# Capsule passes 2 and 3: VectorE sums a pair's exponentials ahead of its second product and inverts them ahead of its logits

**Profile.** How to read it: one execution, slowest core, us unless ns; L and a number is a source line. 1 busy time by engine, 2 the same in 40 slices (tenths; PEclk the granted TensorE clock), 3 DMA queues, 4 the chain that set the end, 5 groups by cost and what they waited for, 6 DMA issues and landing times. The chain is left out here.

```text
span 6052.1 us, 136883 instructions
## 1 busy us (share of the span) xinstructions
PE 3838.1 (63%) x27588; PEld 3360.0 (56%) x27589; DVE 3775.5 (62%) x9468; ACT 1655.6 (27%) x4108; POOL 4499.1 (74%) x5150
## 2 busy tenths in 40 slices
PE   2555555455555477777689989945555665666665
PEld 1444544455545466665578878845555553555554
DVE  5333333556566677777887787775555556666666
ACT  2000000121212333333455565531111113222222
POOL 6777776777777677777778888857777776777775
PEclk9667667667666688888899999977777777888887
DMA  4222222222222355555578877832222222222223
GB/s 126 71 71 71 71 71 70 65 70 73 69 73 71 113 174 170 177 174 172 171 241 250 249 224 250 250 112 68 71 71 71 71 73 59 73 72 72 74 70 98
DMA packets 462305, 702.25 MB, mean 116 GB/s; under 512 B 95985, under 2 KB 218110, under 8 KB 461778
## 3 DMA queue, kind: packets, MB, share of 16 engines
q0 software_dynamic: 125680, 259.25, 17.1%
q10 hardware_dynamic: 210816, 255.92, 13.1%
q1 hardware_dynamic: 125538, 184.63, 9.7%
HBM read 506.20 MB, written 189.54 MB: 115 GB/s over the span
## 5 line engine op out<-in xcount | busy, mean ns | idle before, releaser
L897 POOL DMA_INDIRECT u_parts<-table,src x3080 | 2906.2, 944 | 1033.7 <-issue 920.3
L975 PE MATMUL ps_sum<-u_parts,onehot 128*128 x2928 | 630.4, 384 | 641.2 <-SPq L745 566.4
L1531 DVE SCALAR_TENSOR_TENSOR onehot<-dst,minus_row,beside 128x512 f32<-128x512 f32 x1100 | 817.1, 744 | 308.7 <-issue 230.1
L975 PEld LDWEIGHTS ps_sum<-u_parts,onehot 128*128 128x128 f32 x2928 | 554.4, 283 | 716.4 <-issue 714.1
L897 POOL DMA_INDIRECT ring<-table,src x774 | 738.8, 954 | 265.2 <-issue 233.6
L975 PE MATMUL ps_u<-u_parts,onehot 128*128 x2928 | 547.3, 349 | 553.7 <-SPq L745 503.5
L975 PEld LDWEIGHTS ps_sum<-msg,onehot 128*128 128x128 f32 x4896 | 697.2, 214 | 309.4 <-issue 135.1
L975 PE MATMUL ps_sum<-msg,onehot 128*128 128x128 f32 x4896 | 758.4, 304 | 131.6 <-DVE msg L532 99.9
L975 PEld LDWEIGHTS ps_u<-u_parts,onehot 128*128 128x128 f32 x2928 | 488.8, 254 | 598.8 <-issue 598.6
L1840 DVE TENSOR_TENSOR zu<-ps_u,ring 128x512 f32<-128x512 f32 x732 | 503.2, 687 | 340.2 <-SPq L745 142.5
L1053 PE MATMUL ps_u<-WE_attr,attr_t 128*128 128x512 f32 x488 | 315.1, 733 | 329.8 <-ACT attr_t L1385 329.8
(11 more groups left out here) (224 smaller groups left out, 6461.9 us busy)
## 6 DMA issues: line engine op xcount, KB each, us to landing
ring<-z_rows SPq DMA_DIRECT2D x392, 256.0 KB, 3.7
ring<-table SPq DMA_DIRECT2D x6144, 0.5 KB
hot_rows<-hots ACTq DMA_DIRECT2D x244, 256.0 KB
hots<-hot_rows ACTq DMA_DIRECT2D x244, 256.0 KB, 3.5
z_rows<-ring SPq DMA_DIRECT2D x196, 256.0 KB
u_parts<-table,src POOLq DMA_INDIRECT x3080
table<-hots ACTq DMA_DIRECT2D x122, 256.0 KB
wide<-hot_rows ACTq DMA_DIRECT2D x122, 256.0 KB, 3.4
```

The source lines that it names most:

```text
L897: nc.gpsimd.indirect_dma_start(out=slot(p, c % slots)[:, t * P:(t + 1) * P], out_offset=None, in_=tables[p], in_offset=bass.IndirectOffset ...
L975: last = nc.tensor.matmul(sums[k % len(sums)][:, 0:P], lhsT=(onehot[:, k % HOTS, :, :] if hots_of is None else hots_of)[:, t, :], rhs=rows ...
L1531: V.scalar_tensor_tensor(out=buffers[k % len(buffers)], in0=per_row(dst[:, ds(chunk * TILES, TILES)], [P, TILES, P]), scalar=minus_row0[:, ...
```

**Old kernel.**

- median of 3 runs: 6054.78 us (6054.23 to 6055.17)
- the profiled execution: 6054.11 us, span 6052.1 us
- busy: PE, DVE, ACT, POOL: 63%, 62%, 27%, 74%
- DVE product (L1840), mean: 687 ns
- DVE logits (L1851), mean: 684 ns
- DVE sum of a pair (L1818), mean: 211 ns
- DVE inverse of a pair (L1826), mean: 193 ns
- POOL shares of a pair (L866), mean: 321 ns
- POOL message of a step (L532), mean: 1062 and 1075 ns
- POOL addition of a step (L858), mean: 479 to 502 ns

**Computes.**

```python
xc = _l2norm(x.reshape(num_node, NUM_CAPS, dpc))     # 8 capsules of 16 features
z = xc[src]
u = xc
for _ in range(NITER):                               # 3 iterations
    p = jnp.einsum('ecd,ecd->ec', z, u[trg])         # logits: 8 per edge
    p = jax.nn.softmax(p / TAU, axis=1)
    msg = z * p[:, :, None]
    u = jax.ops.segment_sum(msg, trg, num_segments=num_node)
    u = _l2norm(u + xc)
return u.reshape(num_node, num_dim)
```

**Modification.** In CAPS2 and CAPS3, in every odd step, VectorE's four operations come in another order. Before: product, sum of the pair, logits, inverse of the pair. After: sum of the pair, product, inverse of the pair, logits. No operation is added or removed, and no wait changes its target.

```diff
                     if have(far) and p == CAPS1:
                         sum_exps()
+                    if whole_pair:
+                        sum_pair()
                     if have(near):
 
                         place = ring_at(chunk(near))
...
                                         ring_flat[:, ds(place, TILES * P)], ALU.mult)\
                          .then_inc(zu_ready, 1)
                     if whole_pair:
-                        sum_pair()
+                        invert_pair()
                     if have(far) and p == CAPS1:
                         invert()
                     if have(near):
...
                     if have(far) and p == CAPS1:
                         share()
-                    if whole_pair:
-                        invert_pair()
                     if have(lag) and p == CAPS1:
                         add_step(s.back(lag), k - lag, chunk(lag), p, caps_sums[p])
```

**Outcome.** Change in run time: +1.1%.

The changed kernel takes 6120.32 us (6118.8 to 6121.11, 6 runs) against 6054.98 us for the kernel before, run beside it: a ratio of 1.0108, 95% interval 1.0095 to 1.0121. It is 65 us slower, where 6,040 us was forecast. Its profiled span is 6117.1 us.

A forecast was written before the change was run, and what follows sets the result against it. No engine was held full; loops of waits between VectorE, GpSimd and TensorE set the pace of 3.78 us a pair. 244 pairs at 0.06 us net each gave 15 us saved, so 6,040 us, range 6,005 to 6,072.

The forecast's parts named there:

- The inverse ahead of the logits releases GpSimd earlier: Capsule passes 2 and 3: moving 0.68 us of logits behind the inverse should let GpSimd's shares start earlier.
- the lead: Inverse at about 3322.40 instead of 3322.70 us in the pair shown: net 0.3 us per pair, not 0.9.
- The sum ahead of the product costs about 0.4 us of waiting and gaps: VectorE's cycle per pair: big operations 2.75 us, sum and inverse 0.4, waiting and gaps about 0.4, near 3.6 us.
- The product starts 0.06 us after the sum's end: In the pair shown: exponential ends at 3321.43, a sum of 0.21 us follows, product at about 3321.70 instead of 3321.37.
- VectorE's idle time would absorb part of the new wait: VectorE's waits of 400 us: 49.4 for TensorE absorb part; 19.9 for landing rows should shorten through earlier messages.
- A cycle of VectorE of 3.6 us, under the 3.78 us of before, is a gain: Passes 2 and 3: near 3.6 us against 3.78 gains under 0.2 us a pair; 0.06 us net was expected.
- The way to the other side: ScalarE's exponential, late from waiting for TensorE's sum, stops VectorE: 0.1 us more per pair, 6,078 us; slower had chance 0.24.

**Why the prediction was wrong.**

The main cause: the sum of a pair's exponentials, put directly behind the logits from which the last of them is made, stops VectorE for ScalarE's whole answer, and that stop lies in VectorE's own cycle, which then sets the pace. VectorE stood 124.4 us ahead of the sum for the exponential (198 waits in 244 pairs, and 49 in 49 between 3,200 and 3,400 us), against 2.4 us before, and 63.8 us ahead of the product with no other engine to wait for, against 22.9, between 3,050 and 4,000 us. With the sum put back behind the product, and the inverse left ahead of the logits, the wait was 2.9 us and the kernel took 6053.55 us, 0.9985 of before. With the sum alone moved it took 6148.39 us, 1.0141 of before. The two passes that the change touches took 959.5 us before, 1026.2 us in the changed kernel and 950.3 us with the inverse alone moved.

Point by point:

- *The inverse ahead of the logits releases GpSimd earlier.* Right in direction, and small. Alone it brought 0.15% (interval 0.06 to 0.25%), about 9 us. There was little to gain: in the pair from which the lead was read, GpSimd was idle for 0.20 us ahead of its shares, and only 0.06 us of that lay before the inverse's end. Between 3,200 and 3,400 us its idle time there went from 20.2 us in 53 pairs to 17.0 us in 55 with the inverse alone moved. Added to the moved sum it took the ratio from 1.0141 to 1.0108, 0.33%; some of that is TensorE's granted clock, which dipped (mean 0.97 between 3,300 and 3,400 us) with the sum alone moved and stayed at 1.00 in the changed kernel.
- *The sum ahead of the product costs about 0.4 us of waiting and gaps, so VectorE's cycle is near 3.6 us a pair.* This step failed. In the pair looked at, VectorE stood still for 0.57 us ahead of the sum and 0.21 us behind it, 0.78 us in place of 0.4. The rest of the cycle took 2.95 us, a little less than forecast, so it was 3.73 us. The estimate came from one pair in which the exponential began 0.03 us after the logits. In the changed kernel it begins 0.26 us after them, behind a copy of 0.62 us, a DMA issue of 0.34 us and an eviction of 0.28 us. The Trainium skill ("TensorE: Matmul & The Clock Gate", section "Architectural detail: the array is 16× 32×32, not 1× 128×128") says that ScalarE and VectorE take their queues strictly first in, first out. The trace agrees: the logits end at 3259.39 us, the eviction ahead in ScalarE's program starts at 3259.48, and the exponential only behind it, at 3259.65. With the copy cut to 0.40 us the sum's wait fell to 91.1 us and the two passes by 33.9 us. The exponential itself (0.22 us) and its handover (0.09) are 0.31 us of the 0.57 even where ScalarE is free at once.
- *The product starts 0.06 us after the sum's end.* It did not; nearly all of this gap had been left out. It starts 0.21 us later, since its address (a register operation of 0.10 us on VectorE's queue) and its two waits come behind the sum's wait in the program, and a sum of 0.22 us is too short to hide them. Behind logits of 0.69 us, as before, they had already passed. Taking them ahead of the sum made the two passes 32.9 us shorter.
- *VectorE's idle time would absorb part of the new wait.* It did, and that was not enough. Between 3,200 and 3,400 us the idle time ahead of the product and the sum went from 44.7 us in 53 pairs to 52.8 us in 49, or 0.84 to 1.08 us a pair. In the kernel before (busy us, mean ns, then idle us and what ended it):

```profile
L1840 DVE TENSOR_TENSOR zu<-ps_u,ring 128x512 f32<-128x512 f32 x107 | 73.6, 688 | 44.7 <-PE ps_u L1025 27.4 <-SPq L678 9.3 <-issue 7.4
```

In the changed one:

```profile
L1842 DVE TENSOR_TENSOR zu<-ps_u,ring 128x512 f32<-128x512 f32 x99 | 68.0, 687 | 22.2 <-issue 14.9 <-PE ps_u L1025 5.5 <-SPq L678 1.8
...
L1818 DVE TENSOR_REDUCE psums<-prob 128x8 f32<-128x64 f32 x49 | 10.8, 220 | 30.6 <-ACT prob L1325 30.6
```

The waits for TensorE and for landing rows fell from 36.7 to 7.3 us, and 45.5 us stand in their place where there were 7.4. A pair became 0.31 us longer in this stretch: 0.24 us of idle time and 0.07 us of busy time (152.8 us in 53 pairs to 144.8 in 49), as VectorE's operations overlap less.
- *A cycle of VectorE of 3.6 us, under the 3.78 us of before, is a gain.* This step failed too, and it is the one that turns the sign. The 3.6 us are those of a quiet pair, and the 3.78 us an average with a long stop in it. Every 12 steps, that is 6 pairs, where VectorE begins another round of its loop, its product waits 1.37 us (1.45 us in the kernel before). The kernel before, behind one such stop (it ended at 3214.12 us) and on to the second pair:

```profile
3216.13 0.21 DVE L1818 TENSOR_REDUCE psums<-prob 128x8 f32<-128x64 f32 x1
...
3219.02 0.22 DVE L1818 TENSOR_REDUCE psums<-prob 128x8 f32<-128x64 f32 x1
...
3223.87 0.21 DVE L1818 TENSOR_REDUCE psums<-prob 128x8 f32<-128x64 f32 x1
```

There a pair can take as little as 2.89 us from sum to sum, with no idle time on VectorE, and the next one 4.85 us, with waits for TensorE. So VectorE made up for its stops, and a round took 22.7 us. The changed kernel:

```profile
3243.29 0.22 DVE L1818 TENSOR_REDUCE psums<-prob 128x8 f32<-128x64 f32 x1 [0.58 <-ACT prob L1325]
...
3246.50 0.69 DVE L1842 TENSOR_TENSOR zu<-ps_u,ring 128x512 f32<-128x512 f32 x1 [1.37 <-issue]
...
3248.53 0.22 DVE L1818 TENSOR_REDUCE psums<-prob 128x8 f32<-128x64 f32 x1 [0.53 <-ACT prob L1325]
```

Here no pair between 3,150 and 3,400 us took less than 3.71 us. The round that ends with these lines has pairs of 3.82, 4.14, 3.80, 3.71, 3.73 and 5.24 us, 24.4 us in all, 2.1 us above six of 3.73: the stop is added in full. By estimate, with the 3.6 us forecast for a quiet pair and the same 2.1 us a round, the average would be 3.94 us, still above 3.78. With the product's waits taken ahead of the sum the quiet pair was 3.57 us, just what had been forecast, the average still 3.90, and the kernel took 1.0058 of before. With the halved copy as well they were 3.37 and 3.79 us, and it took 1.0018.
- *The way to the other side was a late ScalarE.* The late ScalarE was named rightly, and priced too low, at 0.1 us a pair; the two passes grew by 66.7 us, or 0.27 us a pair. But waiting for TensorE's sum, the reason that was given, is the smallest part of what ScalarE stands for there. Between 3,100 and 3,500 us ScalarE stood 52.3 us ahead of its evictions behind its own copy and DMA issue, 43.2 us for GpSimd's addition and 25.1 us for TensorE.

That two unlike aids, the product's waits ahead of the sum (1.0058 of before) and the halved copy (1.0054), brought the changed kernel together to 1.0018, while the same halved copy left the kernel before at 0.9996, shows that the time is lost in VectorE's cycle and not in another loop. What is left of 1.0018 was not taken apart.

**What to carry to other kernels.**

An engine that is idle a quarter of the time can still have no room for a wait on another engine's answer to its own last result. Go once round its cycle and add up its operations and every wait that lies on the way. Do not hold the cycle of a quiet pair against an average of before: the average has the long stops in it, and an engine makes up for them only with the room that the change takes away. The one big operation that stood between producer and consumer was what hid the other engine's answer. When reordering, ask for each operation moved up who makes its input and what that engine does first in its queue, and check that the issue of the next operation (addresses, waits) still has something long in front of it. Moving the two halves of a change apart is the cheapest test: here one half was a loss of 1.4% and the other a gain of 0.15%.

**What the runs showed of the hardware that was not expected.**

- The handover from ScalarE's exponential to VectorE's sum took 0.09 us when the sum was next in the queue. With the product's address and waits ahead of it in the program it took 0.20 us (exponential's end at 3253.72, sum at 3253.92); why is not settled. Of the 0.21 us gap behind the sum therefore only 0.14 us were to be had.
- ScalarE's copy of half the columns took 0.40 us and of all 0.62 us: 256 columns save 0.22 us, so by estimate, if the other half costs as much, 0.18 us do not depend on the columns.
- A DMA issue of 0.34 us in ScalarE's program holds up the engine behind it: with the copy ended at 3258.87 us the next eviction began at 3259.48, 0.61 us later, of which the issue is 0.34.
- TensorE's granted clock fell in a stretch in which nothing but VectorE's order had changed. With the sum alone moved, TensorE stood still for 1.55 us up to 3313.26 us; the granted clock was 0.63 from 3,313 to 3,315 us, 0.52 from 3,315 to 3,317 and 1.00 again from 3,317. Twelve matmuls that spread `u` took 1.49 us there, and 0.83 us in a quiet pair of the changed kernel.
